# Attention slots issued in pairs, with a fourth probability buffer

### What is the reference?

```
qkv = xn @ W_qkv + b_qkv + (xn @ A_qkv @ B_qkv) * 2.0        # xn = layernorm(x)
q, k, v = split into 16 heads of 64
attn = softmax(q @ k^T * 64 ** -0.5)
out  = attn @ v                                              # 2048 x 1024
x    = x + out @ W_proj + b_proj + (out @ A_proj @ B_proj) * 2.0
```

### What does the change do?

The loop takes two slots at a time: both score pairs with their exps, then the values of the two slots before. The first slot of a pair waits for the exp of the slot just before it (gs-1) in place of gs-2; the second slot's own wait, on gs-2, is one that is already over by then. There are four PT buffers in place of three; the fourth lies over `Bp_sb`, whose data is used up before the loop. The two score buffers in PSUM stay as they were.

```diff
+    BPSB_OFF = po
     Bp_sb = alloP("Bp_sb", [8, D], BF16)
+    PT3 = M.at("PT3", [128, 2 * QBL], BF16, BPSB_OFF)
...
-    PTS = (PT0, PT1, PT2)
+    PTS = (PT0, PT1, PT2, PT3)
...
-        pt = PTS[gs % 3]
+        pt = PTS[gs % 4]
         if gs >= 2:
-            S.wait("tensor", exp_all[gs - 2])
+            S.wait("tensor", exp_all[gs - 1 if gs % 2 == 0 else gs - 2])
...
-        pt = PTS[gp % 3]
+        pt = PTS[gp % 4]
...
-    for gs in range(NSLOT + 2):
+    assert NSLOT % 2 == 0
+    for gs in range(0, NSLOT + 2, 2):
         if gs < NSLOT:
             emit_st_exp(gs)
+            emit_st_exp(gs + 1)
         else:
-            S.wait("tensor", exp_all[gs - 2])
+            S.wait("tensor", exp_all[gs - 1])
         if gs >= 2:
             emit_pv_slot(gs - 2)
+            emit_pv_slot(gs - 1)
     flush_rescale()
```

### Where does the old version spend its time?

One profiled execution on the slowest core, in us unless ns is written; L12 is line 12 of the kernel. 1 busy time (PEld: TensorE's weight loads), 2 busy tenths in 40 slices (PEclk: granted clock), 3 DMA queues, 4 the chain that ended last, 5 costly groups with the idle time before them and its releaser, 6 DMA issues.

```text
span 2187.3 us, 27591 instructions; the slowest of 8 cores (2177.8 to 2187.3 us)
## 1 busy us (share of the span) xinstructions
PE 1675.3 (77%) x9148; PEld 814.0 (37%) x9194; DVE 1068.7 (49%) x1705; ACT 998.5 (46%) x1358; POOL 275.1 (13%) x591
## 2 busy tenths in 40 slices
PE   0318888989479888667999999999986178888892
PEld 0106666757133222212222222222222056666672
DVE  0374656474565111223555555554553745555653
ACT  0304444535400000046998888878863034444441
POOL 3002121211000111100000000000005011212120
PEclk9858999989779888757999999999988579999996
DMA  9100000000020222120000000000006100000004
GB/s 224 16 0 1 1 1 1 2 1 1 1 39 1 26 24 20 20 87 29 1 0 11 10 15 15 15 15 11 15 15 98 19 1 2 1 2 1 1 1 154
DMA packets 51951, 49.12 MB, mean 22 GB/s; under 512 B 29782, under 2 KB 44118, under 8 KB 49766
## 3 DMA queue, kind: packets, MB, share of 16 engines
q0 software_dynamic: 35424, 26.34, 7.6%
q1 hardware_dynamic: 16390, 21.00, 3.2%
HBM read 52.68 MB, written 10.49 MB: 29 GB/s over the span
## 4 chain that ended last, share of the span: by engine, by line
PE 61%; DVE 13%; ACT 11%; issue 5%; DMA 5%; DVEq 2%; POOL 1%; SPq 1%; ACTq 0%; POOLq 0%
PE PS L620 7%; PE PS L637 7%; PE PS L601 6%; PE PS L1210 6%; PE PS L1242 6%; PE PS L941 6%; ACT PT L1222 5%; PE PS L1246 4%; PE PS L846 3%; DVEq L105 2%; PE PS L1178 2%; DVE atmp L577 2%; DVE gtmp L493 2%; DVE gcsum L496 2%; DMA xr<-xT 2%
## 5 line engine op out<-in xcount | busy, mean ns | idle before, releaser
L1222 ACT ACTIVATE PT<-PS,biasP 128x1024 bf16<-128x1024 f32 x512 | 539.7, 1112 | 85.0 <-PE PS L1215 73.0
L1210 PE MATMUL PS<-Qs,Ks 64*128 64x512 bf16 x512 | 194.6, 380 | 36.9 <-ACT PT L1222 25.0
L1262 DVE RECIPROCAL lrow<-lrow 1x1024 f32<-1x1024 f32 x32 | 209.3, 6541 | 2.9
L1242 PE MATMUL PS<-PT,vaug 128*65 128x512 bf16 x512 | 208.2, 407 | 0.4 <-ACT PT L1222 0.4
L1215 PE MATMUL PS<-Qs,Ks 64*128 64x512 bf16 x512 | 199.0, 389 | 0.0
L1246 PE MATMUL PS<-PT,vaug 128*65 128x512 bf16 x512 | 194.8, 380 | 0.0
L637 PE MATMUL PS<-h1b,wcn 128*128 128x256 bf16 x1536 | 181.0, 272 | 0.2 <-ACT h1b L627 0.2
L609 ACT ACTIVATE h1b<-PS,b1s 128x256 bf16<-128x256 f32 x192 | 75.3, 475 | 228.5 <-PE PS L601 228.5
L637 PEld LDWEIGHTS PS<-h1b,wcn 128*128 128x128 bf16 x1536 | 146.9, 98 | 26.5 <-issue 10.1
L1210 PEld LDWEIGHTS PS<-Qs,Ks 64*128 64x128 bf16 x512 | 47.3, 93 | 280.5 <-issue 280.5
L1044 ACT ACTIVATE qsq<-Qs 128x2048 bf16<-128x2048 bf16 x8 | 15.3, 1909 | 251.6 <-DVE Ks L960 223.3
(11 more groups left out here) (164 smaller groups left out, 2550.2 us busy)
## 6 DMA issues: line engine op xcount, KB each, us to landing
xr<-xT SPq DMA_DIRECT2D x8, 1024.0 KB
wpt<-wph POOLq DMA_DIRECT2D x32, 256.0 KB, 2.8
y<-xr SPq DMA_DIRECT2D x8, 1024.0 KB
wcn<-cw POOLq DMA_DIRECT2D x16, 256.0 KB, 12.1
wpf<-Wproj SPq DMA_DIRECT2D x8, 512.0 KB
wcn<-cw POOLq DMA_DIRECT2D x16, 128.0 KB, 25.8
wgc<-gw POOLq DMA_DIRECT2D x16, 128.0 KB, 25.5
Wv_sb<-Wqkv POOLq DMA_DIRECT2D x8, 256.0 KB, 10.1
```

The lines of the kernel that those rows point to most:

```text
L1210: S.op("tensor", lambda e, kt=kt, p=p, qo=qo, gs=gs: e.matmul(PS[0:128, 2 * QBL * (gs % 2):2 * QBL * (gs % 2) + QBL], Ks[0:64, p * T + kt ...
L1222: exp_all[gs] = S.op("scalar", lambda e, gs=gs, pt=pt, p=p: e.activation(pt[:], PS[0:128, 2 * QBL * (gs % 2):2 * QBL * (gs % 2) + 2 * QBL] ...
L1242: S.op("tensor", lambda e, kt=kt, pt=pt, p=p, pv0=pv0: e.matmul(PS[0:65, pv0:pv0 + QBL], vaug[:, kt * H * 65 + 2 * p * 65:kt * H * 65 + (2 ...
L1262: S.op("vector", lambda e, lrow=lrow: e.reciprocal(lrow[:], lrow[:]), inc="ve", reads=(lrow.name,), writes=(lrow.name,))
```

### How long did it take before?

| | |
|---|---|
| median time of 2 runs | 2188.39 us (2188.04 to 2188.73) |
| the profiled execution's own time | 2188.82 us |
| its span on the slowest core, core 6 | 2187.3 us |
| spans of the 8 cores | 2177.8 to 2187.3 us |
| TensorE matmul (PE) busy | 1675.3 us, 77% |
| VectorE (DVE) busy | 1068.7 us, 49% |
| ScalarE (ACT) busy | 998.5 us, 46% |
| exp of the attention loop (L1222) busy | 539.7 us, x512 |
| idle of ScalarE just before those exps | 85.0 us, of it 73.0 us until the score matmul L1215 |
| granted TensorE clock over the span, core 6 | 0.890 |

### What was expected?

The prediction took the chain of exps and score-matmul handover in each pair of slots to bound the loop: 724 us for 256 pairs plus 17 us for chunks, 741 us, 119 us more; kernel 2308 us, range 2265 to 2380 us.

### What happened to the run time?

Run time went up by 6.5%.

The changed kernel is slower: the ratio to the kernel before is 1.0647, 95% interval 1.0627 to 1.0667, about 142 us on 2190 us. The profiled executions took 2326.74 us after and 2188.82 us before, 137.9 us apart. The attention loop alone is 140 us longer, so the loss lies there.

The account below looks back on a forecast made before the run.

Parts of the forecast that it names:

- The pair's chain: Attention loop, per pair of slots: two exps 1.078 + 1.112 us, 0.15 us to the matmul, 0.49 us to the exp; 2.83 us.
- grouping the matmuls saves nothing on the path: TensorE in the loop: two slots need under 1.75 us, leaving slack, so grouped matmuls shorten nothing on the path.
- a rescale matmul fits into the 1.1 us: TensorE in a pair of slots: the two rescale matmuls of 1.0 us fit into 1.1 us of slack.
- a projection chunk overruns it: TensorE in the loop: a chunk, 1.67 us and one more matmul, overruns the slack by about 0.7 us, 24 times: 17 us.
- the sum of 741 us: Whole attention loop: 724 us for 256 pairs plus 17 us for projection chunks, 119 us more than before.
- a loss of 90 us or more: Loop clock: if half speed comes and goes, score matmuls and projection chunks lengthen, kernel 2400 us or more; 15%.
- The strongest argument against: Loop: TensorE sets today's rate; with a 0.24 us handover, pairs of 2.43 us give 622 us, kernel 2185 us; within 2%: 6%.

### Why was the prediction right, and which terms were off?

The prediction was 2308 us with a range of 2265 to 2380 us and 91% for slower by over 2%. The kernel came to about 2330 us: direction, mechanism and range held. That it came within 22 us is in part luck: errors of both signs stand in its sum for the loop, as shown below.

**The main cause.** The new wait lets the scores of a pair start only when both exps of the pair before have ended. Both score buffers are then free, and so ScalarE has nothing queued. Each of the 256 pairs pays a handover, 0.65 us of empty ScalarE on average: 0.15 us from the end of an exp to the score matmul and about 0.5 us from there to the next exp. That is 166 us of the 222 us in which ScalarE was idle before exps; the kernel before had 85 us of such idle time for everything together. With the paired order and the four buffers kept and only the wait put back to the exp two slots earlier, the kernel took 1.0045 times the kernel before in place of 1.0647. The wait is 132 of the 142 us; about 25 of them are its cost in granted clock, as the run with repeated score matmuls shows (under the missing terms below).

**The pair's chain, predicted at 2.83 us, measured at 2.77 us.** The pieces were read from single places in the kernel before, the one from matmul to exp where ScalarE had run dry, and held: 0.15 us for the release, 0.49 us predicted and 0.52 us measured from matmul to exp. The two exps were priced too high, 2.19 us against 2.12 us, which is 15 us over 256 pairs: 1.078 us is 4.31 us over four exps, while the second exp of a pair starts 1.01 us after the first (2.12 less 1.11). Of the 0.5 us, 0.37 to 0.39 us are the record of one score matmul. The Trainium skill, "TensorE: Matmul & The Clock Gate", section "Single matmul latency", gives (398 + N) / 2.4 ns for a matmul of 128 rows and N output columns at full clock, by which an estimate for N = 512 is 379 ns. The trace agrees with its 0.37 to 0.39 us, though these matmuls have 64 rows and the profile models where a matmul ends. By these records a handover from TensorE costs a whole matmul's latency, however well the matmuls stream otherwise.

**That grouping the matmuls saves nothing on the path.** Right only for TensorE's own time at full clock: it waits 1.16 us a pair for ScalarE, so whatever grouping saved there ended in its idle time. With the wait undone the order is still 0.45% (10 us) slower than before; the gap behind a chunk is then 2.02 us. But given the wait, the paired order saves much. The kernel before with only the wait on its even slots took 1.1454 times its time, against 1.0647 with the paired order: one by one, a rescale matmul stands between the two scores of a pair (0.72 us before the second exp), and the granted clock is 0.50 to 0.83 in place of 0.90 to 1.00. The prediction didn't compare the two orders under the new wait.

**That a rescale matmul fits into the 1.1 us in which TensorE has nothing to do in a pair, and a projection chunk overruns it.** Right where the clock is full: the gap at a rescale is the ordinary 0.63 to 0.67 us, and behind a chunk 1.49 us, 0.84 us more. The prediction had 0.7 us and 24 chunks, 17 us; it counted eight matmuls of a chunk, which has nine and takes 2.14 us (1313.98 to 1316.12). The trace has 21 such gaps, 18 us. At half clock a rescale doesn't fit (rows of both engines, in order of time, others left out):

```profile
1567.79 1.96 PE L1131 MATMUL PS<-lrow,ones_f 1*64 1x512 f32 x2
1571.42 2.12 ACT L1224 ACTIVATE PT<-PS,biasP 128x1024 bf16<-128x1024 f32 x2 [2.77 <-PE PS L1217]
1576.28 3.28 PE L1180 MATMUL PS<-attnq,wpt 128*128 128x512 bf16 x8 [2.72 <-DVE araw L1260]
1580.30 2.12 ACT L1224 ACTIVATE PT<-PS,biasP 128x1024 bf16<-128x1024 f32 x2 [6.76 <-PE PS L1217]
```

The granted clock was 0.55 from 1565 to 1570 us and 0.50 to 1575 us. The rescale matmul takes 1.96 us here, against 1.07 us at full clock, and the gap of ScalarE behind it is 2.77 us. There are seven such gaps in the loop, 2.48 to 2.77 us, together 14.5 us beyond an ordinary handover each.

**Two terms were missing from the sum of 741 us for the loop; it took 762 us.** First, the last chunk of a query block waits for VectorE to empty the accumulators: gaps of 5.38 and 6.76 us (the last row above), about 11 us beyond two ordinary handovers. The kernel before pays 4.46 and 5.63 us in the same places, so they cost hardly anything new, but the sum was built from pairs alone and lost them. Second, the clock. The prediction kept it out of the sum, expected TensorE to be busy for some 60% of the loop (the records show 66 to 78%), and gave 15% to a loss of 90 us or more. The granted clock did fall, to 0.90 to 0.95 in most stretches of 100 us, but that cost about 25 us: with the second score pair computed four times in half of the pairs, which fills TensorE's idle time there and changes no handover, the clock was 0.99 to 1.00 from 1010 us to the loop's end and the kernel took 2303.35 to 2308.44 us, with ScalarE idle for 197.3 us. The account of the 222.3 us closes to a few us: 256 x 0.65 = 166, chunks 18, query-block ends 11, the first exp 2, clock 25, of it the 14.5 us behind rescale matmuls. (2 us of the block ends are clock too: at full clock both gaps were 4.94 us.) So the sum of 741 us lacked 36 us and held 15 us too much for the exps, and only the difference shows in the time.

**The strongest argument against.** Not slower needed a handover of 0.24 us a pair. It is 0.65 us, and the 0.49 us from matmul to exp that spoke against it in the trace of before was the row to trust.

### What carries over to other kernels?

With two buffers between a producer and a consumer, a wait that claims both at once is no longer double buffering: the consumer runs dry once per claim, and the price is release plus the producer's whole latency plus the start of the consumer, to be read from a place in the old trace where that has happened already. Grouping work on an engine that isn't the last to finish brought nothing here even with each buffer's own wait (0.45% slower); with the wait on both buffers it came to 6.5%, and that wait without the grouping to 14.5%. The prices of a wait and of an order don't add up; run each alone. When a change makes TensorE wait in every iteration, price its clock apart from the handover, with a run in which the gaps are filled by harmless repeats.

### What was not expected of the hardware?

Adding work made a kernel faster: repeating score matmuls in TensorE's gaps took off 1.1% (ratio 1.0528 against 1.0647), and the gaps of ScalarE show it as the clock's doing: the handovers are the same 0.63 and 0.67 us, the long gaps behind rescale matmuls are gone.

The order of the same matmuls decides how much clock is lost. The wait alone, in the slot-by-slot order, has the same matmuls per pair of slots as the changed kernel, and its clock was 0.50 to 0.83 against 0.90 to 1.00; it took 1.1454 times the kernel before. With the wait on every slot the clock stayed at 0.50 for the first 290 us of the loop, although TensorE shows as busy for 84 to 85% of that time. The stage before the loop doesn't explain the difference: from 930 to 1000 us the clock is 0.50 in the kernel before, in the changed kernel, with the wait alone and with the repeats. The Trainium skill, "TensorE: Matmul & The Clock Gate", section "Part 1: The HAM clock gate (the "warmup" mystery)", says that the throttled state is the default and that activity releases it. The run with repeats agrees, with the clock up to 1.00. But the busy share in the records doesn't tell whether it will be released: 85.02 of 100 us busy at 0.50 in one kernel, 66.19 of 100 us at 1.00 in the other. Matmuls take longer at half clock, so part of a high busy share is an effect of the low clock. Why the paired order holds the clock better was not settled.
